# Reordering around the stage borders of a block with global-query attention and a ternary feed-forward

**Trace summary.** How to read it: one execution, slowest core, us unless ns; L and a number is a source line. 1 busy time by engine, 2 the same in 40 slices (tenths; PEclk the granted TensorE clock), 3 DMA queues, 4 the chain that set the end, 5 groups by cost and what they waited for, 6 DMA issues and landing times.

```text
span 1785.2 us, 25888 instructions; the slowest of 8 cores (1770.4 to 1785.2 us)
## 1 busy us (share of the span) xinstructions
PE 1685.3 (94%) x7878; PEld 764.4 (43%) x7878; DVE 1144.8 (64%) x1743; ACT 839.3 (47%) x1230; POOL 108.3 (6%) x85
## 2 busy tenths in 40 slices
PE   4988978799899999999999999997799999999999
PEld 2444433344344444444444444443344444444444
DVE  5999678868677877777777677655335343444443
ACT  3777878856556666666656666652010100000000
POOL 0031030000011110111100000000000000000000
PEclk9999999899999999999999999999899999999999
DMA  9988798947534444444243433338687955676671
GB/s 268 312 239 268 223 299 259 290 141 222 175 87 129 129 132 133 139 129 120 93 100 104 124 104 104 87 95 295 135 241 161 210 126 134 138 163 156 148 171 48
DMA packets 303944, 295.83 MB, mean 166 GB/s; under 512 B 208064, under 2 KB 255168, under 8 KB 302912
## 3 DMA queue, kind: packets, MB, share of 16 engines
q1 hardware_dynamic: 292288, 252.22, 53.0%
q10 hardware_dynamic: 11520, 41.95, 6.7%
HBM read 186.12 MB, written 57.67 MB: 137 GB/s over the span
## 4 chain that ended last, share of the span: by engine, by line
PE 78%; DVE 7%; DMA 6%; issue 4%; ACT 2%; SPq 1%; DVEq 0%; ACTq 0%
PE P L1411 22%; PE P L1453 21%; PE P L1393 19%; PE P L1492 6%; PE P L1376 3%; PE P L1379 3%; PE P L1472 2%; DMA wring<-wgT 2%; DVE qneg L604 1%; DVE bnst L586 1%; DVE xn L594 1%; DMA wring<-wq 1%; DMA wring<-wuT 1%; DMA xres<-x 1%; DVE w L613 1%
## 5 line engine op out<-in xcount | busy, mean ns | idle before, releaser
L1183 ACT COPY P<-P 128x512 f32<-128x512 f32 x216 | 123.5, 572 | 659.8 <-PE P L1453 499.7
L1411 PE MATMUL P<-wu,xset 128*128 128x512 fp8e4 x1792 | 424.6, 380 | 0.0
L788 DVE SCALAR_TENSOR_TENSOR h_sb<-P,cgu,g_sb 128x512 f32<-128x512 f32 x256 | 186.9, 748 | 178.6 <-ACT g_sb L1112 152.4
L1453 PE MATMUL P<-wdb,h 128*128 128x512 fp8e4 x1280 | 286.7, 379 | 0.0
L1411 PEld LDWEIGHTS P<-wu,xset 128*128 128x128 f16 x1792 | 175.7, 98 | 212.7 <-issue 2.2
L1393 PE MATMUL P<-gT,xset 128*128 128x512 fp8e4 x896 | 221.7, 380 | 0.0
L1453 PEld LDWEIGHTS P<-wdb,h 128*128 128x128 f16 x1280 | 125.2, 98 | 151.0
L1393 PE MATMUL P<-wg,xset 128*128 128x512 fp8e4 x672 | 173.3, 380 | 0.0
L1126 ACT ACTIVATE hq<-h_sb,hsc 128x1024 int16<-128x1024 f32 x128 | 146.1, 1146 | 20.9 <-DMA hq_s<-hq 15.4
L795 DVE TENSOR_REDUCE hm<-h_sb 128x1 f32<-128x1024 f32 x128 | 150.8, 1214 | 6.3
L934 DVE SCALAR_TENSOR_TENSOR xres<-P,cdv,xres 128x512 f32<-128x512 f32 x96 | 70.4, 748 | 112.1 <-PE P L1453 79.7
(11 more groups left out here) (105 smaller groups left out, 1773.6 us busy)
## 6 DMA issues: line engine op xcount, KB each, us to landing
dring<-wdT SPq DMA_DIRECT2D x64, 512.0 KB, 3.9
hq_s<-hq SPq DMA_DIRECT2D x128, 256.0 KB, 2.5
wring<-wuT SPq DMA_DIRECT2D x56, 512.0 KB, 8.8
wring<-wgT SPq DMA_DIRECT2D x50, 512.0 KB, 16.4
xring<-x ACTq DMA_DIRECT2D x32, 512.0 KB, 9.0
xring<-x SPq DMA_DIRECT2D x32, 512.0 KB, 5.4
xres<-x SPq DMA_DIRECT2D x32, 512.0 KB, 4.5
y<-xres ACTq DMA_DIRECT2D x32, 512.0 KB, 5.4
```

What stands on the lines that cost most here:

```text
L788: e.scalar_tensor_tensor(h_sb[t % 2][:, jj * 512:(jj + 1) * 512], bank, col(cgu, 2 * t + 1), g, ALU.mult, ALU.mult).then_inc(M["h"], 1)
L1183: e.copy(out, bank).then_inc(M[event], 1)
L1411: inst = e.matmul(side[n % 3], blk(rows_of, k), wu8[:, k * I + jj * 512:k * I + (jj + 1) * 512], start=(k == 0), stop=(k == 7))
L1453: inst = e.matmul(bank, blk(hpart(p, part), k), half(wdb[b], k), start=(k == 0 and not seeded), stop=(k == 15), skip_group_check=True)
```

**Timings so far.**

| | before |
|---|---|
| time, median of 3 runs | 1788.02 us |
| profiled execution's own time | 1787.06 us |
| its span on the slowest core | 1785.2 us |
| TensorE busy | 1685.3 us (94%) |
| VectorE busy | 1144.8 us (64%) |
| ScalarE busy | 839.3 us (47%) |
| from 0 to 45 us: TensorE busy, DMA share | 20.30 us, 0.94 |
| from 100 to 220 us: TensorE, VectorE, ScalarE busy, DMA share | 107.05, 99.50, 92.42 us, 0.82 |
| from 220 to 345 us: the same | 102.31, 105.30, 106.25 us, 0.94 |
| from 345 to 470 us: TensorE busy, granted clock | 119.62 us, 0.95 |
| from 470 to 510 us: TensorE busy, granted clock | 34.61 us, 0.91 |
| from 1210 to 1240 us: TensorE busy, DMA share | 27.36 us, 1.00 |

**Computes.**

```
xn = layernorm(x)                                  # x [16, 2048, 1024]
q, k, v = xn@Wq, xn@Wk, xn@Wv                      # [s, 1024] each
gq = sum_s q * softmax(q*SCALE, -1)                # one row for a sequence
p  = gq * k;  gk = sum_s p * softmax(p*SCALE, -1)  # one row for a sequence
attn = q + (gk * v) @ Wr
bit(x, w): act = round(x*127/max|row|);  w3 = clip(round(w/mean|w|), -1, 1);  act@w3.T, rescaled
ffn = bit(silu(bit(xn, w_gate)) * bit(xn, w_up), w_down)   # inner width 4096
y = x + attn + ffn
```

**Change tried.**

- Query: tiles 0 and 1 are multiplied together, block of Wq by block, as the blocks arrive. Loads of x tiles 2 and 3 go out later, and the weight pieces start after five blocks of Wq have been converted.
- Weight pieces: the seven held gate pieces come at the end of the query pass and not at its start. 14 up pieces (before: 8) are summed in the query pass, 18 (before: 24) in the key pass. Rounding is spread over more of the key pass, and the first two rows tiles for gate and up are made in it earlier.
- Key to gate: the first two chunks of gate and up are multiplied between the last key tiles and their sums, gate ahead of up; the gate's results move to another PSUM pair. The turning of the global keys into columns comes once, after the third chunk.
- Gate and up to pairs: TensorE's total of the down weights' absolute sums, and the mean from it, come later, inside the first chunk of the first pair.
- The turn to the last stage: x tiles 0 and 1 are loaded ahead of down blocks 2 to 5, transposed ahead of blocks 4 and 5 and of the last stores of the hidden rows, and normalised ahead of the hidden sums.

```diff
@@ order and rounding of the pieces
-        if t < 12:
+        if t < 9:
             return t - 1
-        return 10 + ((t - 11) * 54 + 19) // 20
+        return 7 + ((t - 8) * 57 + 22) // 23
...
-    PIECE_OF = {"absg": gate_order, "rndg": gate_order, "absu": up_rest + UHELD,
+    PIECE_OF = {"absg": gate_rest + GHELD, "rndg": GHELD + gate_rest, "absu": up_rest + UHELD,
...
-            if t % 4 == 3:
-                out.append(("absu", t // 4))
+            if 3 <= t < 31 and t % 2 == 1:
+                out.append(("absu", (t - 3) // 2))
...
-            if t < 12:
-                out += [("absu", 8 + 2 * t), ("absu", 9 + 2 * t)]
+            if t < 9:
+                out += [("absu", 14 + 2 * t), ("absu", 15 + 2 * t)]
@@ sync_prog
+                    elif PIECES[i] == ("absg", 0):
+                        e.wait_ge(M["cv_wq"], 5)
...
-            for b in range(2, 6):
-                wd_load(b)
             x_rest(0)
             x_rest(1)
+            wd_load(2)
+            wd_load(3)
+            turn_xn(0)
+            turn_xn(1)
+            wd_load(4)
+            wd_load(5)
             for t, cc in whole[4:]:
                 hq_store(t, cc)
             wd_load(6)
-            turn_xn(0)
-            turn_xn(1)
@@ vector_prog
                     row_sums(FPAIR)
                     weight_sum(2)
-                    weight_mean(2)
...
                 if m == 5:
-                    hidden_sums(0)
-                if m == 6:
                     rows_again(0)
                     rows_again(1)
+                if m == 6:
+                    hidden_sums(0)
@@ scalar_prog
-            for t in range(4):
-                x_load(t)
+            x_load(0)
+            x_load(1)
...
             rows_out(0)
+            x_load(2)
+            rows_out(1)
+            x_load(3)
             x_load(4)
             inv_std(2)
-            rows_out(1)
...
@@ tensor_prog
+            def first_queries():
+                for k in range(8):
+                    e.wait_ge(M["cv_wq"], k + 1)
+                    for t in range(2):
+                        e.wait_ge(M["xnT"], t + 1)
+                        for i in range(2):
+                            c = k * D + i * 512
+                            inst = e.matmul(half(pair[t], i), blk(xnT[t], k), wq_sb[:, c:c + 512],
+                                            start=(k == 0), stop=(k == 7))
+                        if k == 7:
+                            inst.then_inc(M["q"], 1)
...
-            key_sum(NT - 2)
-            key_sum(NT - 1)
-            key_column(0)
+            gate_alone(0)
+            key_sum(NT - 2)
+            up_alone(0)
+            gate_alone(1)
+            key_sum(NT - 1)
+            up_alone(1)
             for t in range(ND):
                 for jj in range(8):
-                    gate_up(t, jj)
-                    if t == 0 and jj == 0:
-                        key_column(1)
-            weight_total(2)
+                    if t or jj >= 2:
+                        gate_up(t, jj)
+                    if t == 0 and jj == 2:
+                        key_columns()
...
                     up(*first, 4 * n)
+                    if n == 0:
+                        e.wait_ge(M["g"], 8 * ND)
+                        weight_total(2)
```

More of the change, by code:

```diff
@@ L111, in build_nc @@
     wk_sb = [sb("wk0_sb", [128, 8 * D], BF16, 136.25), sb("wk1_sb", [128, 8 * D], BF16, 72.25)]
-    key_home = [sb("gk0", [128, D], F32, 136.25), sb("gk1", [128, D], F32, 148.25)]
+    key_home = [sb("gk0", [128, D], F32, 144.25), sb("gk1", [128, D], F32, 148.25)]
     wring = cut(sb("wring", [128, 8 * D], F32, 152.25), 8, D)
@@ L201, in build_nc @@
     UHELD = [4, 12, 20, 28]
-    gate_order = GHELD + [k for k in range(32) if k not in GHELD]
+    gate_rest = [k for k in range(32) if k not in GHELD]
     up_rest = [k for k in range(32) if k not in UHELD]
-    PIECE_OF = {"absg": gate_order, "rndg": gate_order, "absu": up_rest + UHELD,
+    PIECE_OF = {"absg": gate_rest + GHELD, "rndg": GHELD + gate_rest, "absu": up_rest + UHELD,
                 "rndu": UHELD + up_rest}
@@ L209, in held @@
         kind, n = p
-        if kind in ("absg", "rndg") and n < 7:
-            return wg8[:, n * 4096:(n + 1) * 4096].bitcast(F32), "gh_ld%d" % n
+        i = {"absg": n - 25, "rndg": n if n < 7 else -1}.get(kind, -1)
+        if i >= 0:
+            return wg8[:, i * 4096:(i + 1) * 4096].bitcast(F32), "gh_ld%d" % i
         i = {"absu": n - 28, "rndu": n if n < 4 else -1}.get(kind, -1)
@@ L472, in turn_xn @@
                     M["xiT%d" % (t % 2)], 16)
-            pieces_through(("wk", 8))
-            for t in range(4):
+            pieces_through(("absu", 18))
+            for t in range(2):
                 x_again(t)
-            pieces_through(rounded(rounded_through(27) - 1))
+            pieces_through(rounded(rounded_through(17) - 1))
             turn_xi(0)
-            pieces_through(rounded(rounded_through(30) - 1))
+            pieces_through(rounded(rounded_through(20) - 1))
             turn_xi(1)
+            pieces_through(rounded(rounded_through(24) - 1))
+            for t in range(2, 4):
+                x_again(t)
             pieces_through(rounded(63))
@@ L660, in ternary, with key_totals @@
                                 saturate=False).then_inc(M["tern"], 1)
-            def key_total(b):
-                e.wait_ge(M["gk_mm"], b + 1)
-                e.tensor_scalar_mul(gkcol[:, 8 * b:8 * b + 8], P6f[:, 0:8],
+            def key_totals():
+                e.wait_ge(M["gk_mm"], 1)
+                e.tensor_scalar_mul(gkcol[:], half(P23, 1)[:, 0:16],
                                     1.0 / SCALE).then_inc(M["gk_col"], 1)
-                e.wait_ge(M["gk_col"], b + 1)
             def rows_normal(t):
@@ L684, in rows_scale, with rows_product @@
                 e.reciprocal(col(xsc, t), col(xinv, t)).then_inc(M["xs"], 1)
+                if t >= 2:
+                    rows_product(t)
+            def rows_product(t):
                 e.tensor_scalar_mul(cgu[:, 2 * t:2 * t + 2], wmean[:, 0:2],
@@ L731, in vector_prog @@
             moments(1)
-            for k in range(4):
+            normalise(1)
+            for k in range(6):
                 query_in(k)
-            normalise(1)
             moments(2)
-            for k in range(4, 8):
+            for k in range(6, 8):
                 query_in(k)
@@ L767, in vector_prog @@
                     weight_sum(1)
[L768 to L774, removed]
+                if t in (4, 6):
+                    rows_normal((t - 4) // 2)
+                if t in (5, 7):
+                    rows_max((t - 5) // 2)
+                    rows_scale((t - 5) // 2)
+                if t in (16, 19):
+                    rows_whole((t - 16) // 3)
+                    rows_product((t - 16) // 3)
             key_share(NT - 1)
@@ L777, in vector_prog @@
             ternaries(64)
-            key_total(0)
             def hidden(t, jj, bank, g):
@@ L815, in vector_prog @@
                     n = 8 * t + jj
-                    hidden(t, jj, half(P23, jj % 2), g_sb[jj % 2])
-                    if n == 1:
-                        key_total(1)
+                    hidden(t, jj, half(P01, jj % 2), g_sb[jj % 2])
+                    if n == 2:
+                        key_totals()
                     if t and 1 <= jj < 5:
@@ L875, in vector_prog @@
                     first, second, third, fourth = quad(p, c)
+                    if n == 0:
+                        weight_mean(2)
                     hidden(*first, side[(4 * n) % 3], g_sb[0])
@@ L1091, in scalar_prog @@
                 sum_abs(0, t)
-                if t % 4 == 3:
-                    sum_abs(1, t // 4)
+                if 3 <= t < 31 and t % 2 == 1:
+                    sum_abs(1, (t - 3) // 2)
             for t in range(NT):
@@ L1096, in scalar_prog @@
                     query_total(1)
-                key_exp(t)
                 if t == 17:
                     key_row(0)
-                if t < 12:
-                    sum_abs(1, 8 + 2 * t)
-                    sum_abs(1, 9 + 2 * t)
+                key_exp(t)
+                if t < 9:
+                    sum_abs(1, 14 + 2 * t)
+                    sum_abs(1, 15 + 2 * t)
                 for n in rounds_of(t):
                     round_piece(n)
-                if t in (25, 28):
-                    rows_up((t - 25) // 3)
+                if t in (15, 18):
+                    rows_up((t - 15) // 3)
             key_row(1)
@@ L1118, in gate_direct @@
                     e.wait_ge(M["h"], n - 2)
-                silu(t, jj, half(P01, jj % 2), g_sb[jj % 2], col(cgu, 2 * t))
+                silu(t, jj, half(P67, jj % 2), g_sb[jj % 2], col(cgu, 2 * t))
             def hidden_up(t, c):
@@ L1136, in scalar_prog @@
             e.wait_ge(M["cgu"], 2)
+            e.preload_act_table_set("silu_and_others")
             e.wait_ge(M["tern"], 64)
-            e.preload_act_table_set("silu_and_others")
```

(78 more changed lines are left out.)

**Forecast.** TensorE is never idle from 510 to 1175 us, so only waits taken away at the borders between stages should shorten the kernel. The terms were summed to 27 us off 1788, giving 1761 us, range 1750 to 1774.

**Effect.** Faster: a run takes 1.2% less time than it did.

| | before | with the change |
|---|---|---|
| median | 1788.82 us (4 runs, 1787.78 to 1791.56) | 1768.60 us (4 runs, 1767.19 to 1770.14) |
| ratio | | 0.9883, 95% interval 0.9866 to 0.9900 |
| profiled execution's own time; span of its slowest core | 1787.06; 1785.2 us | 1767.63; 1765.8 us |
| span, mean of the eight cores | 1776.5 us | 1757.3 us |

The kernel is faster by some 20 us. Some executions of these kernels fall into a slower state, in which the cores of one die show a lower granted clock; all times, medians and ratios here are of the others.

What follows compares the result with a forecast made beforehand.

Steps and rivals of the forecast that it cites:

- The four terms ahead of the turn: Start, 5 us; key pass with query pass, net 2 us; key to gate, 6 us; before the pairs, 3 us.
- The turn: Gate and up to last stage: most of TensorE's 15.4 us wait for transposed rows of x goes; 11 us gained.
- Start: Start of the query pass: tile 1, multiplied with tile 0, is nearly free, and Wq may land earlier; 5 us gained.
- a fuller query pass: Query pass: it receives sums and loads from the key pass; two sums in every second tile may cost 2 us.
- Key pass: Key pass: six sums and loads fewer, about 7 us of ScalarE, half may count; net 2 us with the query pass.
- Key to gate: Last weighted keys to gate: 3.50 us of column turning becomes work in or behind the wait; 6 us gained.
- Gate to pairs: Before the pairs: the wait for the down weights' sum, up to 6.0 us, goes; row sums still gate; 3 us gained.
- The strongest way to slower: Added transfers and sums starve the query pass, early rows block VectorE at the turn; then 1795 us; slower had chance 0.05.

**Why the prediction was right, and where its terms were off.**

The forecast was 1761 us, in a range of 1750 to 1774, faster with a chance of 0.92. The kernel took 1768.6 us, 20 us less than before where 27 were predicted (3.5 us off the key pass less 2 us on the query pass is 1.5 and not 2, so the terms add up to 26.5). The main cause of the gain is the turn from gate and up to the last stage: with this part of the change alone the old kernel became some 11 us faster (0.9938 of its time), and with all of the change but this part 6.8 us (0.9962). The stretch from the first joint product to the first mix product, in the mean of the cores, is 51.0 us before, 39.2 after, 40.8 with this part alone, 50.7 without it. The four terms ahead of the turn were forecast at 16 us together, and their stages gave 6.1.

- **The turn: 11 us predicted, 11.8 measured, but the step named is only one of two.** I put it down to loads of x that no longer queue behind four 1 MB blocks. With x loaded first and its rows normalised ahead of the hidden sums, but its transposes left behind the last stores, the stretch is still 47.4 us, 3.6 less than before, and TensorE waits 5.8 to 10.5 us. The normalised rows then lie ready for 11 to 12 us while the queue of SyncE stands at stores of hidden rows that aren't there yet. Putting the transposes ahead of those stores gives the other 6.6 to 8.3 us. That step needs the first one: before, the transposes were issued only 4.5 to 4.6 us after the second of these rows began to be normalised, on core 1 behind a wait of 10.69 us for x, so without the earlier load they could have gone out hardly sooner. The forecast had no term for the stores; that its number came so near is in part luck.
- **The clock, which the sum left out.** Before, the first mix product after its wait of 15.4 us on core 1 took 3.57 us for 8 matmuls, at a granted clock of 0.50; after, the seven that the trace has took 1.67 us, at 1.00. That is the lower of the two levels of the clock (1.2 against 2.4 GHz) following an idle stretch, on all eight cores before and on none after, and part of why the last stage is 1.2 us shorter after, 2.2 with the turn alone. The Trainium skill, "TensorE: Matmul & The Clock Gate", section "What's actually happening", says that the gate lets half or all of the pulses through by how busy the engine has been; the durations and the granted clock of this trace agree. But half of the cores only moved the slow stretch: after waits of 2.9 to 5.0 us the last 16 matmuls of the joint product took 4.9 to 6.5 us on cores 0, 2, 4 and 6, against 3.6 before, which the 11.8 us already contain.
- **Start: 5 us predicted, less 2 for a fuller query pass; 1.9 measured.** The first key product comes at 183.8 to 185.5 us in five traces with the change's start, against 186.8 and 187.5 in two with the old one. The products of tiles 0 and 1 do end 4 to 5 us earlier (26.7 us on core 0 after, 31.9 on core 1 before). But VectorE's first maximum, which the softmax needs, came only 1.3 us earlier (28.8 to 27.5 us in the mean of the cores), because VectorE was at tiles 2 and 3 when the products ended. I counted the time of TensorE, and at this place VectorE sets the pace; what paces the rest of the query pass was not isolated. That Wq would land earlier held: its last conversion ends at 25.4 us in place of 26.7, in the mean of the cores. With all conversions put first it ended no sooner (25.2 us), so the arrival of the last block holds it. The 2 us for the added sums can't be seen in this stretch.
- **Key pass: 3.5 us predicted, -0.9 measured, and 0.9 gained in the mean of five traces with the change's key pass.** Those five took 148.5 to 151.4 us, against 150.5 before. Six sums and loads left the pass, and ScalarE's busy time from 220 to 345 us fell by 6.0 us on the slowest cores (106.25 to 100.24). But the transposes of the first rows came into the middle of the list of weight pieces. The queue stood before these two for 19.0 us (8.9 before), and ScalarE then waited 14.0 us for up pieces. Not all of that is new: before, it waited there for gate pieces, 7.1 to 11.4 us on the eight cores. With the transposes moved back in the list the queue didn't stand before them, ScalarE waited 10.6 us, and the pass took 146.8 us. So a part of the predicted saving was lost in the queue. How much of that reaches the time is open: the time of that kernel, 0.9885 of the kernel before, is that of the change, 0.9883.
- **Key to gate: 6 us predicted, 4.2 measured.** The mechanism fits: with the key sums put ahead of the four chunks again, the stretch is 2.3 us longer than in the mean of five executions with the chunks between them. The term was mis-sized where it counted the 3.50 us of column turning as saved. The columns took 3.50 and 1.87 us before and take 4.4 us now, behind the third chunk, so about 1 us of it is saved. And 2.37 us of waiting for VectorE came behind the filled gap. The forecast had no term for the clock here either: in the 36 us from the last key product it stood at 0.50 for 13.2 us before, for 6.0 after and for 11.5 with the sums put back, in the mean of the cores. So the chunks in the gap may gain as much by keeping the clock up as by filling the wait; the two were not separated.
- **Gate to pairs: 3 us predicted, 2.2 measured, of which the next stretch gave back 1.3.** The wait that the forecast named was 5.4 us; its 6.0 was that of another sum of weights, in the key pass. The first of the pairs' products now fits into the wait, as predicted. TensorE still stands 4.2 to 4.3 us on every core: 1.0 to 2.2 us for the transposed rows, which the forecast did not count, and 2.0 to 3.3 for the row sums, which it did. The first up product behind them took 2.4 to 3.6 us for 8 matmuls after, 3.4 in the mean of the cores, and 2.3 before, against 1.89 at the higher level of the clock. That is 1.1 of the 1.3 us; the total of the weight sums, which now lies in that stretch, takes the other 0.1 to 0.3.

The strongest way to slower, a starved query pass, did not come: its DMA share rose from 0.86 to 0.96 from 100 to 185 us, and TensorE waited there as before.

**What to carry to other kernels.**

In a queue that is issued in order, ask of every entry what it waits for before asking how many bytes it moves: a transpose that was ready stood behind stores that were not, and weight loads stood behind a transpose that was not. When work is moved into a gap of TensorE, count the gain at the engine that sets the pace of the next stage, and read the granted clock behind the gap before and after. Compare stages by the mean of all cores when the slowest core is another one in each trace.

**What was not expected of the hardware.**

Cores with the same program and the same amount of data differ by up to 12.5 us in the key pass of one execution after the change (143.8 to 156.3 us), and by 3.9 us before (148.5 to 152.4). The time is that of the slowest core, so a fast core gains nothing. What drives them apart was not tried; the ends of the slow cores' key passes show ScalarE waiting for up pieces (from 186 to 340 us, 12.8 to 13.1 us on cores 0, 1 and 4, against 3.0 us on core 3).
